# A decoder layer on one core: an exponential ahead of K's evictions, and GpSimd products, a normalisation, routing and scatters at other places of the step plan

### What is the reference?

```python
x = x + self_attention(layernorm(x))     # q, k, v, o: bitlinear; scores (head x head) per token
x = x + cross_attention(layernorm(x), ctx, mask)
x = x + moe(layernorm(x))                # 8 experts, top 2, 448 hidden

def cross_attention(q, kv, mask):        # 32 batches, 56 queries, 1500 keys, 16 heads of 8
    Q = q @ Wq + bq
    K, V = kv @ Wkv + bkv
    attn = softmax(where(mask, -inf, Q @ K.T * 8 ** -0.5))
    return (attn @ V) @ Wo + bo
```

### What does the change do?

A token "e" stands before K1 and K2 in the table of the steps. At it ScalarE does the exponentials of the stage behind, which it then leaves out at that stage. GpSimd's products w0_0 and w1_0 and VectorE's s1_0 stand one or two stages later. The second normalisation is one stage later, its transposes at the start of the next step, the queries and their split one stage later. The routing's parts stand farther apart, in other steps, and the scatters of the first 12 tiles go from steps 27 to 29 into steps 29 and 30.

```diff
--- before.py
+++ after.py
@@ -88,7 +88,7 @@
 
 
 RINGED = ("T", "K", "V", "m", "M", "O", "A", "gX", "gq", "gY", "gW", "gN", "gQ", "Y", "RT", "RL", "RM")
-PER_STEP = set("CDVTKSPEBbNOARMWm")
+PER_STEP = set("CDVTKSPEBbNOARMWme")
 MAXIMA = [(n, g, u) for n in range(B) for g in range(G) for u in range(MT)]
 
 
@@ -100,9 +100,9 @@
     "m m K0 A",
     "m m T1 P0_0 + S0",
     "m m V2 P1_0",
-    "m m T2 K1",
+    "m m T2 e K1",
     "m m P0_1 + S1",
-    "m m M1 K2",
+    "m m M1 e K2",
     "m m R1 P1_1 P0_2",
     "m m + S2",
     "m m P1_2 D",
@@ -140,12 +140,12 @@
 CHAIN = {
     -9: {1: "a0 a1 pa", 2: "a2", 3: "a3", 11: "a4", 12: "a5"},
     -8: {2: "gX"},
-    -7: {1: "gq_0", 6: "w0_0", 10: "s1_0 w1_0"},
-    -6: {1: "s2_0", 2: "s3_0", 3: "x_0", 5: "y0_0", 6: "y1_0", 9: "y2_0 o0_0", 10: "y3_0", 12: "o1_0 st_0"},
+    -7: {1: "gq_0", 8: "w0_0", 11: "w1_0", 12: "s1_0"},
+    -6: {2: "s2_0 s3_0", 3: "x_0", 5: "y0_0", 6: "y1_0", 9: "y2_0 o0_0", 10: "y3_0", 12: "o1_0 st_0"},
     -5: {1: "gq_1", 5: "w0_1", 8: "s1_1", 9: "w1_1", 12: "s2_1"},
     -4: {1: "s3_1", 2: "x_1", 5: "y0_1", 6: "y1_1", 9: "y2_1 o0_1", 10: "y3_1", 12: "o1_1 st_1"},
-    -3: {2: "ld", 4: "q0", 5: "q1 pq", 6: "q2 q3", 8: "gY", 9: "gW", 10: "l0 pl l1", 12: "gN"},
-    -2: {1: "gQ", 2: "sp0 sp1 qc"}}
+    -3: {2: "ld", 4: "q0", 5: "q1 pq", 6: "q2 q3", 8: "gY", 9: "gW", 11: "l0 pl l1"},
+    -2: {0: "gN", 2: "gQ", 3: "sp0 sp1 qc"}}
 CHAIN_3 = {
     -6: {1: "a0 a1 pa", 2: "a2", 3: "a3", 4: "a4", 6: "a5 gX", 8: "gq_0", 9: "w0_0", 10: "w1_0", 11: "gq_1"},
     -5: {1: "s1_0", 2: "s2_0 s3_0 x_0", 4: "y0_0 y1_0", 7: "y2_0", 8: "y3_0 o0_0", 11: "o1_0 st_0 w0_1", 12: "w1_1"},
@@ -168,11 +168,11 @@
     1: {0: "o1.2_1 st.2_1 ld.2", 5: "q0.2 q1.2 pq.2", 6: "q2.2", 7: "q3.2", 8: "gY.2", 9: "gW.2", 10: "l0.2 pl.2", 11: "l1.2",
         12: "gN.2"},
     2: {0: "gQ.2 sp0.2 sp1.2 qc.2"},
-    10: {7: "Y0", 9: "Yp0 Yn0", 11: "RN0 RT0"}, 11: {1: "RL0"},
-    18: {7: "Y1", 9: "Yp1 Yn1", 11: "RN1 RT1"}, 19: {1: "RL1"},
-    26: {7: "Y2", 9: "Yp2 Yn2", 11: "RN2 RT2"}, 27: {1: "RL2", 2: "RQ0 RX0", 4: "RA0", 6: "RB0", 9: "RC0", 11: "RM0", 12: "RS0_0"},
-    28: {1: "RS0_1 RS0_2", 2: "RS0_3", 7: "RS0_4 RS0_5 RS0_6 RS0_7"}, 29: {5: "RS0_8 RS0_9 RS0_10 RS0_11"},
-    30: {10: "XW0 XW2"},
+    11: {5: "Y0", 9: "Yp0"}, 12: {3: "Yn0 RN0", 5: "RT0", 7: "RL0"},
+    19: {5: "Y1", 9: "Yp1"}, 20: {3: "Yn1 RN1", 5: "RT1", 7: "RL1"},
+    26: {5: "Y2", 9: "Yp2"}, 27: {2: "Yn2 RN2", 4: "RT2", 6: "RL2", 8: "RQ0 RX0", 10: "RA0"},
+    28: {1: "RB0", 2: "RC0", 5: "RM0"}, 29: {11: "RS0_0 RS0_1"},
+    30: {0: "RS0_2 RS0_3 RS0_4 RS0_5 RS0_6 RS0_7 RS0_8 RS0_9 RS0_10 RS0_11", 10: "XW0 XW2"},
     31: {1: "XW1", 2: "Y3 Yp3", 3: "Yn3 RN3 RT3", 4: "RL3 RQ1 RX1", 5: "RA1 RB1", 6: "RC1 RM1", 8: "RS1_0 RS1_1", 9: "RS1_2"},
     B: {KT: "Y4 Yp4 Yn4 RN4 RT4 RL4 RQ2 RX2 RA2 RB2 RC2 RM2 RS2_0"}}
 
@@ -186,7 +186,7 @@
         return 0 <= w + 1 < B
     if kind in ("O", "A", "E"):
         return 0 <= w - 1 < B
-    if kind in ("B", "b"):
+    if kind in ("B", "b", "e"):
         return 0 <= w < B
     return True
 
@@ -236,7 +236,7 @@
             elif name[0] in "YRX":
                 head, _, u = name.partition("_")
                 items.append((head.rstrip("0123456789"), (int(head[-1]), int(u)) if u else (int(head[-1]),)))
-            elif name[0] in "CDVTKSPEBbNOAWZ":
+            elif name[0] in "CDVTKSPEBbNOAWZe":
                 if wanted(name[0], w):
                     items.append((name[0], tuple(int(x) for x in name[1:].split("_") if x)))
             else:
@@ -899,10 +899,13 @@
             for w in STEPS:
                 for k, items in enumerate(PLAN[w]):
                     kt = k - 1
-                    if 0 <= w < B and kt > 0:
+                    if 0 <= w < B and kt > 0 and ("e", ()) not in PLAN[w][k - 1]:
                         exponentials(w, kt)
                     for kind, i in items:
-                        item(kind, w, i)
+                        if kind == "e":
+                            exponentials(w, kt + 1)
+                        else:
+                            item(kind, w, i)
 
             def turn_slots(j):
                 act.wait_ge(xsT_mm, j + 1)
```

### Where does the old version spend its time?

The page is one execution under the profiler, slowest core; times in us unless marked ns, Lnnn a source line. Parts: engine busy times, 40 slices in busy tenths (PEclk is TensorE's granted clock), DMA queues, the critical chain, the costliest instruction groups (busy, mean ns, idle before and its releaser), DMA issues.

```text
span 1278.2 us, 38842 instructions
## 1 busy us (share of the span) xinstructions
PE 996.6 (78%) x16092; PEld 591.5 (46%) x16092; DVE 793.9 (62%) x1725; ACT 644.5 (50%) x1007; POOL 641.5 (50%) x650
## 2 busy tenths in 40 slices
PE   2255878888788879888887788888898977739993
PEld 1213444444445445545554455455454544416662
DVE  2565667767577677767767776666757655334443
ACT  3213345556466556656665466566555454513331
POOL 2656445564655565455556455655542553136651
PEclk9757678889999999989999999899989798859997
DMA  8433233233444343435443434344433336201113
GB/s 161 128 81 89 50 106 108 61 105 100 115 108 123 94 131 98 118 86 135 118 111 96 124 102 120 91 121 120 119 105 105 91 81 175 67 15 41 38 36 94
DMA packets 158783, 126.70 MB, mean 99 GB/s; under 512 B 59447, under 2 KB 153040, under 8 KB 158610
## 3 DMA queue, kind: packets, MB, share of 16 engines
q1 hardware_dynamic: 150834, 119.54, 34.9%
q0 software_dynamic: 3264, 4.20, 1.3%
q10 hardware_dynamic: 4512, 0.49, 0.4%
HBM read 38.39 MB, written 5.50 MB: 34 GB/s over the span
## 4 chain that ended last, share of the span: by engine, by line
PE 45%; DVE 24%; DMA 8%; POOL 7%; issue 7%; ACT 6%; ACTq 1%; SPq 1%; POOLq 0%; DVEq 0%
DVE mthird L1490 14%; PE PS L976 9%; PE PS L1009 7%; PE PS L1016 6%; PE PS L1035 5%; PE PS L959 5%; DMA scr_ctx<-cx 4%; PE PS L1190 3%; ACT probs L802 3%; PE PS L1161 2%; PE PS L1170 2%; ACT kpart L831 2%; PE PS L1000 2%; DMA Kst<-kpart 1%; PE PS L1179 1%
## 5 line engine op out<-in xcount | busy, mean ns | idle before, releaser
L1490 DVE TENSOR_REDUCE mthird<-PS 120x1 f32<-120x500 f32 x768 | 479.4, 672 | 282.6 <-PE PS L1035 280.8
L802 ACT ACTIVATE probs<-PS 125x896 f32<-125x896 f32 x384 | 346.3, 922 | 64.4 <-PE PS L959 63.3
L976 PE MATMUL PS<-probs,V 125*17 125x112 f32 x6144 | 239.9, 278 | 54.3 <-ACT probs L802 53.3
L1035 PE MATMUL PS<-Kst,Qs 62*56 62x500 bf16 x1536 | 204.5, 421 | 62.0 <-DVE mthird L1490 32.7
L710 POOL TENSOR_TENSOR K<-K,kpart 128x512 f32<-128x512 f32 x96 | 111.3, 1160 | 263.6 <-ACT kpart L831 263.6
L976 PEld LDWEIGHTS PS<-probs,V 125*17 125x17 f32 x6144 | 133.4, 101 | 165.5 <-ACT probs L802 80.5
L959 PE MATMUL PS<-Qs,Kst 64*128 64x56 bf16 x6144 | 153.6, 189 | 1.4 <-issue 1.4
L959 PEld LDWEIGHTS PS<-Qs,Kst 64*128 64x128 bf16 x6144 | 109.9, 96 | 82.5 <-issue 78.9
L1009 PE MATMUL PS<-ctxT,Wk 128*128 128x512 f32 x192 | 117.8, 699 | 37.7 <-DVE mthird L1490 24.8
L830 ACT ACTIVATE K<-PS,bias 128x512 f32<-128x512 f32 x96 | 66.0, 687 | 146.1 <-PE PS L1009 142.9
L1016 PE MATMUL PS<-Wv,ctxT 128*125 128x128 f32 x768 | 123.8, 313 | 0.1
(11 more groups left out here) (211 smaller groups left out, 1022.0 us busy)
## 6 DMA issues: line engine op xcount, KB each, us to landing
Kst<-kpart SPq DMA_DIRECT2D x576, 128.0 KB, 2.5
cbuf<-ctx SPq DMA_DIRECT2D x32, 750.0 KB
Qs<-qpart SPq DMA_DIRECT2D x42, 56.0 KB, 3.2
Kst<-ones SPq DMA_DIRECT2D x6, 384.0 KB
wd<-w_down SPq DMA_DIRECT2D x1, 1792.0 KB, 11.9
wu<-w_up SPq DMA_DIRECT2D x1, 1792.0 KB, 14.1
wg<-w_gate SPq DMA_DIRECT2D x1, 1792.0 KB, 8.0
back<-scr_pair SPq DMA_DIRECT2D x8, 224.0 KB, 3.6
```

What stands on the lines that cost most here:

```text
L802: nc.scalar.activation(probs[:, kt % 2], PS[0:KP, 2 * (kt % 2):2 * (kt % 2) + 2, 0:4 * PC], ACT.Exp, scale=SCALE).then_inc(probs_ready, 1)
L976: last = nc.tensor.matmul(PS[32 * c:32 * c + VC, 4, r * PC:(r + 1) * PC], V[:, b % 2, kt, j, :], pr[:, j * PC:(j + 1) * PC], start=(kt == ...
L1035: last = nc.tensor.matmul(bk[a * SIDE:a * SIDE + S, 0:GK].rearrange("q (k p) -> q k p", p=KP), Qs[side, c % 2, j, at:at + S], Kst[side, n ...
L1490: v.tensor_reduce(mthird[:, u, g:g + 1], bk[0:MP, 0:GK], AX.X, ALU.max).then_inc(max_taken, 1)
```

### What were the times without the change?

| what | value |
|---|---|
| profiled execution, time and span | 1280.07 us, 1278.2 us |
| TensorE busy, matmuls | 996.6 us (78%) |
| VectorE, ScalarE, GpSimd busy | 793.9, 644.5, 641.5 us |
| row maxima on VectorE, L1490 | 479.4 us, x768 |
| exponentials on ScalarE, L802 | 346.3 us, x384, 922 ns each |
| stretch 601 to 632 us: TensorE, VectorE, ScalarE busy, granted clock | 27.52, 24.50, 19.69 us, 1.00 |
| stretch 663 to 695 us: the same | 25.32, 20.08, 17.90 us, 0.95 |
| stretch 1000 to 1030 us: the same | 27.61, 19.06, 15.38 us, 0.82 |
| one scatter of the routing on GpSimd, L741 | 0.94 us |

### What happened to the run time?

Change in run time: -3.5%.

The kernel takes 1243.06 us (median of 4 runs, 1242.16 to 1243.80), beside 1286.46 us for the one before in the same comparison: a ratio of 0.9654, 95% interval 0.9608 to 0.9700. The profiled execution has a span of 1241.1 us, 37.1 us less than before.

A forecast was written before the change was run, and what follows sets the result against it. TensorE was taken to bound the attention steps, about 31 us each, with gaps from ScalarE's program order. Gains of 36 + 14 + 3 = 53 us from 1285 gave 1232 us; predicted 1233 us, range 1210 to 1262.

The forecast's parts named there:

- After K's second and third projection TensorE stands 1.01 us twice, for exponentials; the token closes that.: Attention steps: ScalarE evicts K before the next exponentials; an early 0.92 us exponential fits ScalarE's idle time; such waits total 53.3 us.
- Not every gap comes back: 1.2 of 2.0 us in each of 30 steps, 36 us.: Attention steps: the early exponential recovers only part of TensorE's two gaps, 1.2 us per step, 36 us in all.
- VectorE as the reason to discount: After K's third projection: row maxima wait on VectorE in places, so 1.2 of 2.0 us per step was taken.
- GpSimd's product stands ahead of K's split; 2 us in 7 steps, 14 us.: Every fourth step: a 2.33 us product delays K's parts, TensorE waits 2.63 us; moving product and transposes gains 14 us.
- the transposes would come close to their producer again: Second normalisation, every fourth step: a faster step brings its moved transposes near their producer, a reason for only 2 us each.
- The scatters hold up K's splits; 3 us.: Steps 28 and 29: the first batch's scatters, 0.94 us each, delay K's splits; moving them gains 3 us.
- The routing that is spread costs the same work, nothing taken.: Routing work spread over other steps: its cost is unchanged, so no gain was counted.
- the 53 us predicted: Whole kernel: total gain of 36 us from the exponential, 14 from every fourth step and 3 from the scatters.
- The time on the other side, 1290 us by VectorE's pace: Strongest opposing case: VectorE's maxima, 479 us in all, set the pace and closed gaps reopen; no separate chance given.
- The fear that a denser step is granted less clock: Late steps ran at granted clock 0.82; denser steps could be granted less, counted only in the range.

### Why was the prediction right in its direction and its size, and wrong in where the gain comes from?

The time went from 1286 to 1243 us, a ratio of 0.9654 (0.9608 to 0.9700). The main cause is the removal of waits behind long items in engine queues, at three places. With the routing's work and its scatters moved alone the kernel took 1268.3 us against 1284.4 (ratio 0.9869), with the early exponential alone 1271.2 us (0.9889), with GpSimd's products moved alone 1279.7 us (0.9952), and with all but the early exponential 1260.6 us (0.9802). Added up in one order: routing 16 us, products and second normalisation 8, the exponential on top some 19 (the last from ratios of two comparisons). Alone the routing gave more than the exponential, but their intervals overlap. The second normalisation was not run alone; the runs leave some 2 us for it.

**"After K's second and third projection TensorE stands 1.01 us twice, for exponentials; the token closes that."** Right as a mechanism. In the step read from the trace the products with V came closer by 1.08 us, and all waits of this kind fell from 53.3 to 5.1 us.

**"Not every gap comes back: 1.2 of 2.0 us in each of 30 steps, 36 us."** This is the term that was most mis-sized: 13 us alone, some 19 us with the other changes. In the six steps in which only the early exponential acts, the full change brought 0.67 us each, not 1.2. With the early exponential alone, the waits for exponentials fell by 44.5 us and 31.3 us came back: 10.6 for row maxima, 13.1 for the last maxima before the shift's transpose (0.69 us in each of 19 steps, hidden before behind the wait for the exponentials), 7.6 for the transfers of K's parts. The prediction named VectorE as the reason to discount and took too little; it did not see that the chain from K's eviction to the maxima that need its parts was nearly as long as the stages between them. In the step read after the change it takes 10.05 us: K's eviction starts at 608.85 us, GpSimd splits from 610.20 to 613.27, and TensorE goes on at 618.90 when the parts have landed. The last transfer that it waited for, in the critical view of the kernel after (start, length, what):

```profile
614.50 4.26 DMA Kst<-kpart
```

That is more than the 2.5 us that these transfers take from issue to landing in the median; what the time consists of no run here shows. In a kernel with the row maxima taken over half of the columns the early exponential was worth 9 us, and TensorE's waits for the parts rose from 26.2 to 43.1 us: relieving VectorE does not free this gain. That the transfers then hold it rests on these waits, as no run shortened the transfers.

**"GpSimd's product stands ahead of K's split; 2 us in 7 steps, 14 us."** The mechanism was right: with the products alone behind the splits the waits for the parts fell from 18.1 to 9.2 us, 6.6 us of it in the steps that have the moved products. The size was too high: products and normalisation together are worth 8 us (1268.3 us with the routing's part alone, 1260.6 with these beside it). The prediction also said that the transposes would come close to their producer again, and they did: TensorE's waits for the normalised rows went from 5.8 to 13.3 us without the early exponential, and to 9.0 in the full change. Steps 5, 9, ... 25 look better in the trace (19.8 us less) than the timed runs allow, as part of the normalisation's cost only moved over the step's end.

**"The scatters hold up K's splits; 3 us."** About right: moved alone they gave 5 us (ratio 0.9963, 0.9934 to 0.9992), and TensorE's waits of 2.73 and 2.76 us for K's parts in steps 28 and 29 were gone.

**"The routing that is spread costs the same work, nothing taken."** This step failed. The work is the same, 3.27 us of normalisation in step 18 before and elsewhere after, but its place was worth some 11 us (16 for the routing's part, less 5 for its scatters; a difference of two runs, as it was not run without the scatters). In step 18 before, it stood in VectorE's queue between two row maxima together with self-attention's sums; TensorE waited 3.43 us for a ring bank. Steps 10 and 18 went from 36.2 to 30.6 and 30.7 us. The prediction asked what the work costs, and not what stands behind it; the steps of over 36 us (10, 18 and 27) among neighbours of 28 to 33 were in the trace. The Trainium skill states the rule in "PSUM — Partial Sum Buffer" (Engine vs sequencer instructions): "ScalarE/VectorE/GpSimdE queues are strict FIFO." The trace agrees: the maximum whose scores were ready did not start before the 5 us of other items ahead of it were done.

That the sum came out near is luck: of the 53 us predicted, the early exponential was taken some 17 us too high and the products with the normalisation 6, the scatters 2 us too low and the routing's work 11, which leaves the 43 us measured. The time on the other side, 1290 us by VectorE's pace, did not come: maxima of half the length took the kernel to 1247.9 us against 1288.0, 40 us less, so VectorE's pace does cost time, but it did not take back more than the early exponential gave. The fear that a denser step is granted less clock did not come true either. The mean over the timed executions was 0.881 before, 0.880 with the early exponential alone, 0.893 with the routing's part alone and 0.896 with the full change (each mean from 4 executions, the first from 13): the clock rose with the routing's part and not with the exponential.

### What carries over to other kernels?

In a software-pipelined kernel ask of every item not only what it costs but what stands behind it in its engine's queue: compare the lengths of the pipeline's steps, and where one is longer than its neighbours, look for the long item between two that the bottleneck needs. Before a gap is counted as a gain, follow the next producer chain (here eviction, split, transfer, maxima) and see how much room it has: the stages that it spans get no shorter than the chain, and here the chain and VectorE took back 31 of 44 us. Look also for a second wait that hides behind the first. Moving work that nothing waits for into a step with room can pay even where its cost is unchanged: here it took 5.5 us off a step and put 1.4 us onto the two steps together that received it, twice.

### What did the runs show of the hardware?

A wait of TensorE can cost more than its length. In step 18 before, the 3.43 us wait was followed by a stretch at a lower granted clock; the windows view of the kernel before, and of the kernel with the routing's part alone (columns: stretch, its length and the busy times of TensorE, weight loads, VectorE, ScalarE and GpSimd, granted clock, DMA share, GB/s):

```profile
724.00:728.00 4.00, 3.81 (x72) 2.41 (x72) 2.64 (x6) 2.20 (x4) 0.00 (x0) 0.57 0.50 162
```

```profile
709.00:722.00 13.00, 10.10 (x239) 5.17 (x239) 9.08 (x19) 8.01 (x11) 8.72 (x8) 1.00 0.44 116
```

Sixteen products took 0.95 us in the first instead of 0.58. The same is left in the kernel after, where TensorE waits 3.01 us for K's parts in step 18: granted clock 0.72 from 700 to 712 us. The two levels are 1.2 and 2.4 GHz, as the Trainium skill has them in "TensorE: Matmul & The Clock Gate" (Part 1), which puts the lower one down to a TensorE that was idle before. The length of the one wait does not decide it here: in the kernel after, a stretch at half the clock follows a wait of 0.88 us (at 676.25 us), while in the kernel before the waits of 1.01 us at 621.15 and 626.44 us leave the full clock. The windows view of the kernel after, then of the kernel before:

```profile
677.00:680.00 3.00, 3.00 (x45) 2.47 (x40) 2.33 (x4) 1.25 (x2) 2.76 (x4) 0.50 0.53 146
```

```profile
620.00:630.00 10.00, 7.36 (x177) 3.81 (x174) 7.88 (x15) 6.62 (x9) 9.25 (x10) 1.00 0.45 121
```

The clock also goes with the spread of the kernel before: of 13 executions the fastest, 1279.8 us, had a mean granted clock of 0.890, the slowest, 1291.8 us, one of 0.873. Over the whole kernel TensorE was busy 996.6 us before and 979.6 after, for the same instructions.
